# Two cross-attention layers on one core: VectorE's second block transpose moved from behind the fifth row maximum of a phase to behind the fourth

## What was changed

The call of `flip_attn(t - 3)` moves up by one place in VectorE's list of a phase: it now stands between max3 and max4. Nothing else changes, on VectorE or on any other engine. The closing part of the list, behind the last phase, keeps its order.

```diff
                 maximum(t, 3)
-                maximum(t, 4)
                 if live(t - 3):
                     flip_attn(t - 3)
+                maximum(t, 4)
                 maximum(t, 5)
```

## What the kernel has to compute

```python
q = hidden @ Wq + bq                       # 128 x 256
k = context @ Wk + bk                      # 128 x 64
v = context @ Wv + bv                      # 128 x 64
scores = einsum(q, k) / sqrt(8) + mask     # 32 heads, 128 x 128 each
attn = softmax(scores, axis=-1)
out = einsum(attn, v) @ Wo + bo            # 128 x 256
x = out + hidden
y = (x - mean(x)) * rsqrt(var(x) + 1e-6) * gamma + beta
```

## The kernel as it stood

| What | Value |
|---|---|
| median of 3 runs | 337.25 us (337.24 to 338.6) |
| the profiled execution | 336.4 us, of which 334.3 us from the first to the last instruction |
| TensorE (PE) busy | 288.1 us, 86% |
| TensorE's weight loads (PEld), beside it | 194.0 us, 58% |
| VectorE (DVE) busy | 273.6 us, 82% |
| ScalarE (ACT) busy | 207.9 us, 62% |
| GpSimd (POOL) busy | 191.2 us, 57% |

### Profiler output for the unedited kernel

How to read it: one execution, slowest core, us unless ns; L and a number is a source line. 1 busy time by engine, 2 the same in 40 slices (tenths; PEclk the granted TensorE clock), 3 DMA queues, 4 the chain that set the end, 5 groups by cost and what they waited for, 6 DMA issues and landing times.

```text
span 334.3 us, 8307 instructions
## 1 busy us (share of the span) xinstructions
PE 288.1 (86%) x2896; PEld 194.0 (58%) x2896; DVE 273.6 (82%) x630; ACT 207.9 (62%) x499; POOL 191.2 (57%) x330
## 2 busy tenths in 40 slices
PE   8256299599998998999999999999999999888871
PEld 5255276377666775776666666666665666454330
DVE  3526448489988998999989999999999999999563
ACT  2701157377776776777777777777777777666730
POOL 7213305476766776776666666666666666544433
PEclk9956769899999999999999999999999999999998
DMA  7584776714674446344633444444444444430000
GB/s 280 148 257 116 196 212 174 220 42 119 183 246 133 120 128 183 95 119 130 168 102 99 121 111 108 126 134 133 128 126 132 132 133 130 132 109 15 10 31 31
DMA packets 34554, 44.40 MB, mean 133 GB/s; under 512 B 11856, under 2 KB 28240, under 8 KB 31696
## 3 DMA queue, kind: packets, MB, share of 16 engines
q1 hardware_dynamic: 33952, 43.27, 45.1%
q10 hardware_dynamic: 560, 0.59, 0.5%
HBM read 33.10 MB, written 9.96 MB: 129 GB/s over the span
## 4 chain that ended last, share of the span: by engine, by line
PE 39%; DVE 33%; DMA 15%; issue 8%; SPq 2%; ACT 2%; POOL 1%; POOLq 0%; ACTq 0%
DVE row_max L508 17%; DMA q_stack<-max_parts 10%; PE misc_bank L765 8%; PE s_bank L665 7%; PE oT_bank L748 7%; PE t_bank L688 6%; DMA q_scratch<-q_parts 4%; DVE o_sb L529 4%; PE qkv_bank L714 4%; DVE attnT L570 2%; DVE z L577 2%; DVE recip L535 2%; DVE max_parts L516 2%; PE qkv_bank L720 2%; PE qkv_bank L724 1%
## 5 line engine op out<-in xcount | busy, mean ns | idle before, releaser
L508 DVE TENSOR_REDUCE row_max<-s_bank 128x4 f32<-128x512 f32 x256 | 168.8, 678 | 36.0 <-PE s_bank L665 35.0
L403 ACT ACTIVATE probs<-t_bank 128x512 f32<-128x512 f32 x247 | 142.9, 602 | 74.0 <-PE t_bank L688 73.6
L688 PE MATMUL t_bank<-q_stack,k_stack 75*128 75x512 bf16 x247 | 95.5, 389 | 18.6 <-DMA q_stack<-max_parts 13.2
L665 PE MATMUL s_bank<-k_stack,q_stack 72*128 72x128 bf16 x1024 | 101.1, 223 | 10.5 <-DMA k_stack<-k_scratch 9.5
L665 PEld LDWEIGHTS s_bank<-k_stack,q_stack 72*128 72x128 bf16 x1024 | 75.0, 99 | 54.8 <-issue 18.4
L332 POOL TENSOR_TENSOR rstd<-var_eps,minus_half 128x1 f32<-128x1 f32 x31 | 17.0, 549 | 53.3 <-DVE var_eps L585 53.3
L341 POOL TENSOR_TENSOR attn<-o_sb,recip 128x256 f32<-128x256 f32 x30 | 18.8, 626 | 40.6 <-DVE recip L535 40.6
L209 POOL TENSOR_TENSOR q_rest<-qT,q_parts 128x256 f32<-128x256 f32 x30 | 20.1, 670 | 34.2 <-ACT q_parts L412 34.2
L688 PEld LDWEIGHTS t_bank<-q_stack,k_stack 75*128 75x128 bf16 x247 | 24.1, 98 | 24.4 <-DMA q_stack<-max_parts 9.3
L765 PE MATMUL misc_bank<-wo_sb,attnT 128*128 128x256 f32 x124 | 34.0, 396 | 4.2 <-DVE attnT L570 4.2
L412 ACT ACTIVATE qT<-qkv_bank,bq_scaled 128x128 f32<-128x128 f32 x60 | 22.2, 369 | 24.2 <-PE qkv_bank L724 21.3
(11 more groups left out here) (93 smaller groups left out, 370.3 us busy)
## 6 DMA issues: line engine op xcount, KB each, us to landing
q_stack<-q_scratch SPq DMA_DIRECT2D x32, 576.0 KB
q_scratch<-q_parts SPq DMA_DIRECT2D x32, 192.0 KB, 6.3
k_stack<-k_scratch SPq DMA_DIRECT2D x32, 144.0 KB
in_sb<-inputs SPq DMA_DIRECT2D x3, 1024.0 KB, 7.4
x_sb<-x SPq DMA_DIRECT2D x4, 512.0 KB, 5.5
result<-y SPq DMA_DIRECT2D x16, 128.0 KB, 1.7
k_scratch<-k_parts SPq DMA_DIRECT2D x48, 32.0 KB, 3.6
mask_sb<-mask SPq DMA_DIRECT2D x1, 1024.0 KB, 6.9
```

Source lines behind the costliest of these rows:

```text
L403: nc.scalar.activation(probs[:, u % 2, kv], t_of(g)[:], ACT.Exp).then_inc(exp_done, 1)
L508: nc.vector.tensor_reduce(row_max[:, u % 2, GROUP * kv:GROUP * (kv + 1)], s_bank[(KV * u + kv) % S_BANKS][:].rearrange("p (g s) -> p g s", ...
L665: mm = nc.tensor.matmul(to[:, g * S:(g + 1) * S], q_stack[0:TERM_ROWS, slot, GROUP * kv + g], k_stack[0:TERM_ROWS, slot, kv], start=(g == ...
L688: mm = nc.tensor.matmul(t_of(g)[:], k_stack[0:STACK_ROWS, slot, kv], q_stack[0:STACK_ROWS, slot, GROUP * kv:GROUP * (kv + 1)], start=True, ...
```

## Expected

In the second layer, TensorE's projection waits for `attnT` and VectorE in turn for S7. 4.7 less 0.55 and 0.52 gives 3.6 us, so 337.25 becomes 333.6 us; range 332.3 to 335.8.

## On the chip

The kernel now needs 1.2% less time.

The changed kernel takes 333.68 us in the median of 6 runs (332.37 to 334.18), against 337.25 before: a ratio of 0.9878, with a 95% interval of 0.985 to 0.9906. That is 3.6 us by the medians. The profiled execution took 333.99, with a span of 331.9.

The account below looks back on a forecast made before the run.

Parts of the forecast that it names:

- Steps 1 and 2: Second layer: earlier transpose starts the projection 0.22 behind T6; max7's 0.28 wait goes, phase 8.20 us, 0.18 slack left.
- 17 x 0.28 = 4.7: Gross gain in us: VectorE's 0.28 wait for S7 removed in each of phases 15 to 31.
- Steps 3 and 4: Max4 0.42 us later, under 0.6 of cover; transpose's wait for GpSimd's `attn`, 0.8 of cover; both cost nothing.
- Step 5: T4 stays where it is, waiting for ScalarE, 2.32 us behind the variance's last instruction; the slack stands.
- slack of 0.18: Margin in us left in the second layer between when S7 allows max7 and when VectorE is free for it.
- Step 6: T7 next waits for the DMA of the maxima, landing 2.76 to 2.96 us after issue; max1 free, just.
- Step 7: Losses: 0.11 us in each of phases 15 to 19 through `transpose_y`, 0.55; two late DMA landings of 0.26, 0.52.
- Step 8: First layer, and phases 13 and 14: TensorE full or no wait for S7, so cost and gain nothing.
- The landing: Rival: in the second layer, later DMA landings of the maxima take the gain; 335.8 us, at worst 338.0; chance 0.16.
- The lock between VectorE and GpSimd: Rival: GpSimd's `y` instruction holds the moved transpose for 0.72 us; 7.5 us slower, 344.7; chance 0.04.

## Looking back

### Why the prediction was right, step by step

**Steps 1 and 2, with a term too small.** The projection starts 0.23 behind T6 and max7 no longer waits. But VectorE's phase became 8.11, not 8.20: the gain is 0.37 and not 0.28. The term "17 x 0.28 = 4.7" took the idle time in brackets for the whole of the loss. VectorE's instructions overlap, and an idle time is counted from the end of the one before. The starts tell it. In the kernel before, phase 21, from max3 to the residual:

```profile
221.85 1.29 DVE L508 TENSOR_REDUCE row_max<-s_bank 128x4 f32<-128x512 f32 x2
223.17 0.45 DVE L570 STREAM_TRANSPOSE attnT<-attn 128x256 f32<-128x256 f32 x1
223.54 1.25 DVE L508 TENSOR_REDUCE row_max<-s_bank 128x4 f32<-128x512 f32 x2
225.06 0.69 DVE L508 TENSOR_REDUCE row_max<-s_bank 128x4 f32<-128x512 f32 x1 [0.28 <-PE s_bank L665]
225.67 0.41 DVE L577 TENSOR_TENSOR z<-misc_bank,x_bo 128x256 f32<-128x256 f32 x1
```

In the changed kernel, the end of phase 21 (max4 to max7, residual) and then max3, transpose and max4 of phase 22:

```profile
223.95 2.45 DVE L508 TENSOR_REDUCE row_max<-s_bank 128x4 f32<-128x512 f32 x4
226.32 0.41 DVE L577 TENSOR_TENSOR z<-misc_bank,x_bo 128x256 f32<-128x256 f32 x1
...
230.97 0.69 DVE L508 TENSOR_REDUCE row_max<-s_bank 128x4 f32<-128x512 f32 x1
231.69 0.45 DVE L570 STREAM_TRANSPOSE attnT<-attn 128x256 f32<-128x256 f32 x1
232.06 2.45 DVE L508 TENSOR_REDUCE row_max<-s_bank 128x4 f32<-128x512 f32 x4
```

Before, max3 to residual was 225.67 - 221.85 = 3.82. Now it is (231.69 - 230.97) + (232.06 - 231.69) + (226.32 - 223.95) = 0.72 + 0.37 + 2.37 = 3.46. Of the 0.36, 0.32 is the distance from max6 to max7 (0.92 against 0.60), and the rest that a maximum behind a wait takes 0.61 until its successor starts, and one without 0.57.

**Steps 3 and 4, free, as forecast.** Max4 came later and nobody waited for it, and the transpose started 0.72 behind max3, as it does behind any maximum. `attn` was there. Even one place earlier brought no loss.

**Step 5** held in so far as max7 never waited after phase 15, so the slack of 0.18 was enough.

**Step 6, in its bounds.** The DMA of the maxima in phase 19 of the changed kernel, issue and the weight load of T7:

```profile
206.52 0.74 SPq L275 DMA_DIRECT2D q_stack<-max_parts  x1
...
209.31 0.10 PEld L688 LDWEIGHTS t_bank<-q_stack,k_stack 75*128 75x128 bf16 x1 [0.42 <-DMA q_stack<-max_parts]
```

It is 2.79, between the bounds 2.76 and 2.96, and near the lower one. In three of the 15 phases that wait it was over the upper one: 2.99, 3.01 and 3.10. The 2.06 estimated from the Trainium skill ("SBUF — State Buffer", section "The DMA setup-cost knee") is 0.7 too short when it is counted from the start of the issue, as the prediction counted it, and no T7 would have waited by it. But the issuing instruction itself takes 0.74, and from its end, 207.26, to the weight load it is 2.05; in the row of the prediction, from 313.42 to 315.46, it is 2.04. Counted from there the trace agrees with the estimate.

**Step 7, about right.** The variance's last instruction and max1 in phase 20, behind a phase with `transpose_y`, and in phase 22, without:

```profile
211.52 0.15 DVE L585 TENSOR_SCALAR var_eps<-mean_var 128x1 f32<-128x1 f32 x1
211.73 0.69 DVE L508 TENSOR_REDUCE row_max<-s_bank 128x4 f32<-128x512 f32 x1
...
227.90 0.15 DVE L585 TENSOR_SCALAR var_eps<-mean_var 128x1 f32<-128x1 f32 x1
227.97 0.68 DVE L508 TENSOR_REDUCE row_max<-s_bank 128x4 f32<-128x512 f32 x1
```

They are 0.21 and 0.07 apart: 0.14 lost, where 0.11 was taken. (Of the five phases it happened in four; T7 of phase 15 did not wait in this execution.) In the later phases the landing costs something oftener than twice, since the phase is tighter than I had it: of the 16 distances between projections nine are 0.10 to 0.17 over 8.11. All 16 together are 130.96 - 16 x 8.11 = 1.2 us over, where the prediction subtracted 1.07.

**Step 8, right, and the total.** By the second layer's windows the change is worth 4.8 us, 1.2 more than the sum said. The term of step 2 explains it: 16 x 0.37 = 5.9 in place of 4.7, with the 1.2 of step 7 taken off. The seventeenth wait, that of phase 31, brought nothing: behind that projection it is 25.8 us before and now. The first layer was not quite without gain either: from phase 12 to 13 it is 8.29 us in all four profiles of the change, alone, with memsets or repeated, and 8.37 or 8.38 in the four that have the first layer in its old order. The medians give 3.6 and the ratio 337.25 x 0.0122 = 4.1, with an interval of 3.2 to 5.1 that holds both. That the median met the forecast of 333.6 within 0.1 us is therefore partly luck of the first layer, whose length varies more than that.

**The rivals.** The landing did not take the gain: it takes 0.1 to 0.2 us in some phases. The lock between VectorE and GpSimd did not show: the transpose is 0.45 long at its new place too.

### What to carry to other kernels

A long wait is worth no more than the wait it causes on the engine that is the next bound: here 0.46 us on TensorE gave 0.37, and nothing once VectorE had 0.5 us more to do. To size the gain, take distances between starts in a stretch without the wait, not the idle time of the row. Then look for the next thing late (here a DMA of 24 KB) and put independent work of the same queue ahead of the instruction that waits for it.

### What was not expected of the hardware

TensorE's granted clock sometimes falls behind a pause, well inside the kernel. In the changed kernel T7 of phase 14 waited 1.62 us for the DMA, and in the 5 us behind it the granted clock is 0.66 of full speed on average, so that for part of it TensorE ran at 1.2 and not at 2.4 GHz. In the kernel before the wait at the same place was 0.73 us, and the clock stayed. T7, then the window 167 to 172 us, of the changed kernel:

```profile
166.74 0.39 PE L688 MATMUL t_bank<-q_stack,k_stack 75*128 75x512 bf16 x1 [1.62 <-DMA q_stack<-max_parts]
...
167.00:172.00 5.00, 5.00 (x41) 3.14 (x40) 2.76 (x7) 2.76 (x7) 0.81 (x2) 0.66 0.47 129
```

The window 165.7 to 170.7 us of the kernel before:

```profile
165.70:170.70 5.00, 5.00 (x61) 3.47 (x64) 4.21 (x12) 3.90 (x10) 1.34 (x3) 1.00 0.56 164
```

There were 61 matmuls in 5 us, and 41 here. The same happened in the kernel before with two memsets, late in the second layer, behind a wait of 1.11 us for ScalarE:

```profile
293.30 0.39 PE L693 MATMUL t_bank<-q_stack,k_stack 75*128 75x512 bf16 x1 [1.11 <-ACT probs L405]
293.62 1.94 PE L753 MATMUL oT_bank<-probs,v_later 128*32 128x256 f32 x16
```

The products with the values took 1.94 us in place of 1.07, and the phase 9.83 in place of 8.61. Waits of 0.8 to 1.1 us stand in the last phases of every kernel here, and mostly the clock stays. In the 14 profiles it fell five times in phase 14, behind waits of T7 of 1.51 to 1.79 us, and not in the nine where this wait was 1.46 or less; and four times in the last phases, behind waits of 1.04 to 1.11. The length of the wait does not decide it alone: the three waits of 1.04 in the last phases of the kernel before were followed by no fall, nor was one of 2.14 at 104.23 in the changed kernel with two memsets. What does was not tried. Each fall costs 1 to 2 us, which is part of the spread between runs; it may be why one memset could not be seen in the totals, which is not shown.
